# Top-k of a fused cross-attention and expert kernel: two batch groups taken first, the other two inside the first expert steps

## The chip, the cores and the metric

The kernel runs on one core of one Trainium2 chip. The metric is the device time in microseconds (us), the median of several runs.
Names of the engines: PE is the matrix engine, DVE the vector engine, ACT the scalar engine, POOL the GpSimd engine, and SP the engine that issues the DMAs of this part.

## The reference

```python
x = x + xattn(layernorm(x), ctx, ctx, bias, Wq, Wk, Wv, Wp)     # x: 64 batches x 128 tokens x 128
# expert layer, 8 experts, on xn = layernorm(x):
affinity = softmax(einsum('bsd,ed->bse', xn, gate_w)).transpose(0, 2, 1)   # batch, expert, token
gating, idx = top_k(affinity, 32)                # each expert picks 32 of the 128 tokens of each batch
x_in = xn[b, idx]
h = silu(x_in @ w_gate[e].T) * (x_in @ w_up[e].T)                # 128 -> 512
x_e = h @ w_down[e].T                                            # 512 -> 128
out = zeros.at[b, idx].add(gating * x_e)
x = x + out
```

Per batch and expert the indices of the 32 largest affinities are needed, and their values as factors.

## The kernel before

The attention fills the first 790 us. What follows is the expert layer, in which the work is cut into 4 rounds `r` of 16 batches, and each round into 8 steps `e`, one for each expert. 16 batches times 8 experts are 128 rows, so one group of 16 batches has its affinities in one tile of 128 partitions and 128 tokens (`affT[:, r, :]`).

**Routing** (`routing`, L641 to L788) runs between attention and experts: a softmax over experts, four transposes, and then the top-k on DVE. One top-k round of one group is three instructions: `max` gives the 8 largest values (L690), `max_index` their places (L694), `match_replace` strikes them out (L698). Each needs the one ahead; the semaphore `routing_chain` counts them. `max_index` and `match_replace` are two instructions in a trace (a MATCH_VALUE_LOAD ahead). 32 tokens take four top-k rounds. Before, `take(dve, k, 0, 1)` does this for group 0 alone, and `tokens(dve, 1, 0, 1)` makes its token lists `pick` and its factors `gain`: a cast, a 32x32 transpose, a scaling, a matmul on PE (`regrouped`, L705), a copy and a second transpose. Here all other engines wait.

**Gather ahead** (the first lines of each engine's part in `experts`): the rows of x for round 0 are picked by matrix products with one-hot matrices. For each of four quads `m` of 4 batches DVE compares `pick` with a ramp of numbers (`hot_rows`, L1126, into `hot_t`), PE turns the result by 8 transposes into `bk_h` (`turn`, L900), DVE copies it to `hot` (`hot_columns`, L1142), PE multiplies it four times with the high and the low half of x (`gather`, L914 and L915), and ACT copies each product into `x_in` (L1035). `hot_t` and `bk_h` exist once. Between the quads DVE does `take(dve, m, 1, R)`, one top-k round of groups 1, 2 and 3, and at the end their `tokens`.

**Expert steps** (`step` in each engine's part): 24 matmuls of 512 columns into `bk_g` and `bk_u` (`projections`, L933 to L935), silu on ACT (L1045), the product `hid_f` on DVE (`hidden`, L1152), its high half on ACT (L1052) and its low half on POOL (`hid_lo`, L1098), and 48 matmuls of 128 columns for the step before (`down`, L947 to L949); then `gated` (L1160), `y_hi` and `y_lo` (L1104), and four DMAs on SP into `y_all` (`move`, L868). In even steps a quad of the next round is prepared: DVE does `hot_rows` first of all, and PE does `turn` behind its second projection. Odd steps hold three of its gathers. `scatter_rows` (tile `back`) in even steps makes what adds the results to x a round later.

The order on each engine is written out by hand, and semaphores connect the engines. The scratch of the routing lies in `y_all`, which the moves of the round write. So PE waits for `pick_ready` in the second projection of step 0, at

```python
if isinstance(k, int) and k == 1 and base == UP:
    pe.wait_ge(pick_ready, 1)
```

and no move comes before that. Of each round, steps 0 and 1 are written out, and steps 2 to 7 are a hardware loop over pairs (`rounds`); rounds 1 and 2 are a loop too.

Of the kernel before, what the change touches and what calls it, by code (L numbers as in the profile page):

```python
# [5 lines left out]
ALU = mybir.AluOpType  # L6
ACT = mybir.ActivationFunctionType
AX = mybir.AxisListType.X
F32 = mybir.dt.float32
# [4 lines left out]
WSCALE = 16.0  # L14
# [623 lines left out]
            slots(pe, lambda t, par: [step(t, par, g) for g in range(GROUPS)])  # L638


def routing(nc, v, scratch, bk_aff, bk_idx):  # L641

# [4 lines left out]
    R = B // 16  # L647
    used = [0]
# [14 lines left out]
    top, total, share = part(B), part(B), part(B)  # L663
    shifted, weights = part(B, E), part(B, E)
    aff = part(R, 4, 4, E)
    affT = part(R, S)
    vals, idx_f, idx_g, vals_T = (part(R, CAP) for _ in range(4))
    idx = part(R, CAP).bitcast(U32)
# [14 lines left out]
    def take(dve, k, first, end):  # L683
# [12 lines left out]
        for r in range(first, end):  # L696
# [2 lines left out]
                                    in_values=affT[:, r, :], imm_value=-1.0).then_inc(chain, 1)  # L699
            count[0] += 1  # L700

    def regrouped(pe, call, first, end):

        pe.wait_ge(idx_ready, call)
        nc.tensor.matmul(bk_idx[:, CAP * first:CAP * end], regroup.rearrange("p a b c d -> p (a b c d)"),  # L705
                         flat(idx_f[:, first:end, :]), start=True, stop=True).then_inc(idx_written, 1)

    def tokens(dve, call, first, end):

        quads = slice(4 * first, 4 * end)  # L710
        dve.wait_ge(chain, count[0])
        nc.vector.tensor_copy(idx_f[:, first:end, :], idx[:, first:end, :]).then_inc(idx_ready, 1)

        done(dve, nc.vector.transpose(flat(vals_T[:, first:end, :]), flat(vals[:, first:end, :])))
        done(dve, nc.vector.tensor_scalar(flat(gain[:, quads, :]), flat(vals_T[:, first:end, :]), 1.0 / WSCALE,
                                          None, ALU.mult))
        dve.wait_ge(idx_written, call)
        done(dve, nc.vector.tensor_copy(flat(idx_g[:, first:end, :]), bk_idx[:, CAP * first:CAP * end]))

        done(dve, nc.vector.transpose(pick[:, quads, :, :].rearrange("p a b c -> p (a b c)"),  # L720
                                      flat(idx_g[:, first:end, :])))

    with nc.Block() as block:
        @block.scalar
        def _(act):
            act.wait_ge(shifted_ready, 1)
            nc.scalar.activation(weights, shifted, ACT.Exp).then_inc(exp_ready, 1)

        @block.gpsimd
        def _(pool):  # L730

            columns = ident[:, :].rearrange("p (q j c g) -> p q j c g", q=4, j=4, c=E // 4)
            for j in range(4):
                for c in range(E // 4):
                    g = nc.gpsimd.tensor_copy(regroup[:, :, j, :, c], columns[:, :, j, c, :].rearrange("p q g -> p g q"))
            g.then_inc(regroup_ready, 1)

        @block.tensor
        def _(pe):
            pe.wait_ge(aff_ready, 1)  # L740
            for r in range(R):
                m = nc.tensor.transpose(bk_aff[:, S * r:S * (r + 1)], aff[:, r, :, :, :].rearrange("p a b c -> p (a b c)"),
                                        ident[:, :])
            m.then_inc(aff_written, 1)
            pe.wait_ge(regroup_ready, 1)
            regrouped(pe, 1, 0, 1)

        @block.vector
        def _(dve):
            def over_experts(a):  # L750
                return a.rearrange("p (a b) -> p a b", b=1).to_broadcast([S, B, E])


            done(dve, nc.vector.tensor_reduce(top, logits[:, :, :], AX, ALU.max))
            nc.vector.tensor_tensor(shifted, logits[:, :, :], over_experts(top), ALU.subtract).then_inc(shifted_ready, 1)
            dve.wait_ge(exp_ready, 1)
            done(dve, nc.vector.tensor_reduce(total, weights, AX, ALU.add))
            done(dve, nc.vector.reciprocal(share, total))
            for r in range(R):
                at = slice(16 * r, 16 * (r + 1))  # L760
                a = nc.vector.tensor_tensor(
                    aff[:, r, :, :, :].rearrange("p q j e -> p j q e"),
                    weights[:, at, :].rearrange("p (j q) e -> p j q e", j=4),
                    share[:, at].rearrange("p (j q c) -> p j q c", j=4, c=1).to_broadcast([S, 4, 4, E]), ALU.mult)
            a.then_inc(aff_ready, 1)
            dve.wait_ge(aff_written, 1)
            done(dve, nc.vector.tensor_copy(flat(affT), bk_aff))
            for k in range(CAP // 8):
                take(dve, k, 0, 1)
            tokens(dve, 1, 0, 1)  # L770
    return take, regrouped, tokens


def experts(nc, v):
# [4 lines left out]
    M = 4  # L779
# [4 lines left out]
    with ExitStack() as ctx:  # L784
# [46 lines left out]
        def rounds(eng, step):  # L831


            def one(r, gather, scatter):
                step(r, 0, 0, gather, False)
                step(r, 1, 1, gather, scatter)
                with eng.Fori(2, E - 1, 2) as e:
                    step(r, e, 0, gather, False)
                    step(r, e + 1, 1, gather, False)

            one(0, R > 1, False)
            if R > 2:
                with eng.Fori(1, R - 1, 1) as r:
                    one(r, True, True)
            if R > 1:
                one(R - 1, False, True)
# [4 lines left out]
                return e // 2  # L851
            return (e - odd) // 2

        take, regrouped, tokens = routing(nc, v, y_flat[:, :].bitcast(F32), bk_u[0][:, :], bk_u[1][:, :])
        block = ctx.enter_context(nc.Block())

        @block.sync
        def _(sp):
            def move(r, e):

                sp.wait_ge(y_lo_ready, E * r + e + 1)
                sp.nop(nofuse=True)
                if e == 0:
                    if some(M * r):
                        sp.wait_ge(scatter_written, M * r)
                to = slice(CAP * (e % 4), CAP * (e % 4 + 1))
                for q in range(4):
                    sp.dma_start(y_all[to, e // 4, q, :, :, :], y[CAP * q:CAP * (q + 1), :, :, :]).then_inc(y_moved, 16)  # L868

            def store(r, m):  # L870

                sp.wait_ge(out_ready, M * r + m + 1)
                sp.nop(nofuse=True)
                b = 16 * r + 4 * m
                at = bass.ds(b, 4) if not isinstance(b, int) else slice(b, b + 4)
                sp.dma_start(out[:, at, :], x_sb[:, at, :]).then_inc(stored, 16)

            def one(r, stores):
# [12 lines left out]
        @block.tensor  # L891
        def _(pe):
# [26 lines left out]
            def projections(r, e, n, ic):  # L919
# [5 lines left out]
                for bk, written, free, base in ((bk_g, gate_written, silu_ready, 0), (bk_u, up_written, hid_f_ready, UP)):  # L925
                    if some(k - 1):
                        pe.wait_ge(free, k - 1)
                    if isinstance(k, int) and k == 1 and base == UP:
                        pe.wait_ge(pick_ready, 1)
                    at = bass.ds(base + e * I + ic * 128, 128)  # L930
                    o = bk[ic % 2][:, :]
                    hi, lo = x_in[:, par, 0, e, :], x_in[:, par, 1, e, :]
# [47 lines left out]
            def step(r, e, odd, with_gather, with_scatter):  # L980
# [7 lines left out]
                if with_gather:  # L988
                    if later and not odd:
                        scattered(r)  # L990
                    gather(r + 1, m, 2) if odd else turn(r + 1, m)
                projections(r, e, n, 2)
                if not (isinstance(n, int) and n == 0):
                    if later and not odd:
                        scattered(r)
                    down(n - 1, e - 1 if not isinstance(e, int) or e > 0 else E - 1, 1 - odd)
# [13 lines left out]
            for m in range(M):  # L1010
                for q in range(4):
                    gather(0, m, q, True)
                    if q == 1 and m < M - 1:
                        turn(0, m + 1)
            regrouped(pe, 2, 1, R)
            rounds(pe, step)

            pe.wait_ge(silu_ready, IC * E * R)
# [102 lines left out]
        def _(dve):  # L1121
# [58 lines left out]
            def step(r, e, odd, with_gather, with_scatter):  # L1180
                n = E * r + e
                m = quad_of(e, odd)
                if with_gather and not odd:
                    hot_rows(r + 1, m)
                hidden(n, 0)
                hidden(n, 1)
                if with_gather and not odd:
                    hot_columns(r + 1, m)
                hidden(n, 2)
                if not odd and not (isinstance(n, int) and n == 0):  # L1190
                    scatter_rows(M * r + m - 1)
                if not (isinstance(n, int) and n == 0):
# [4 lines left out]
                if with_scatter:  # L1197
                    add(r - 1, 0, bk_q[0])
                hidden(n, 3)
                if with_scatter:  # L1200
                    for m in range(1, M):
                        add(r - 1, m, bk_q[m])

            hot_rows(0, 0)
            for m in range(M):
                hot_columns(0, m, True)
                if m < M - 1:
                    hot_rows(0, m + 1)
                take(dve, m, 1, R)
            tokens(dve, 2, 1, R)  # L1210
            nc.vector.nop().then_inc(pick_ready, 1)
            rounds(dve, step)
            scatter_rows(M * R - 1)
            gated(E * R - 1, R - 1, E - 1)
# [36 lines left out]
```

## Time and profile before

| | us |
|---|---|
| median of 3 runs | 1128.38 |
| lowest, highest | 1127.79, 1129.33 |
| profiled execution, its own time | 1129.07 |
| its span in the trace | 1127.3 |
| PE busy | 1066.8 (95% of the span) |
| DVE busy | 888.7 (79%) |
| ACT busy | 810.8 (72%) |
| POOL busy | 683.3 (61%) |

Busy shares are means over parts with different limits. The places in time are: attention to 791 us, routing of group 0 to 804.6, gather ahead to 822.3, rounds 0 to 3 from there, at about 74 us each, and the end. A matmul's duration in the trace is longer than the distance to the next, since they are pipelined; distances between starts tell what they cost.

### The profile page before, as it was taken

How to read it: one execution, taken by the hardware profiler on the slowest of the kernel's cores; microseconds unless marked ns; L12 is line 12 of the kernel's file. 1: busy time of each engine (PE TensorE's matmuls, PEld its weight loads, DVE VectorE, ACT ScalarE, POOL GpSimd, SP SyncE). 2: the span in 40 equal slices, each digit the busy share in tenths (PEclk: the TensorE clock that was granted, in tenths of full speed). 3: DMA queues.
4: the chain of work that ended last, by engine and by line, in shares of the span. 5: the costliest groups of instructions: out<-in, count | busy, mean ns of one | idle time of the engine just before them, and what ended most of it. 6: DMA issues, size and time to landing. Idle time of an engine off the chain costs nothing. (4 is left out here: it accounts for less than half of the span.)

```text
span 1127.3 us, 46562 instructions
## 1 busy us (share of the span) xinstructions
PE 1066.8 (95%) x13640; PEld 868.2 (77%) x13640; DVE 888.7 (79%) x3847; ACT 810.8 (72%) x2407; POOL 683.3 (61%) x1155
## 2 busy tenths in 40 slices
PE   4999999999999999999999999998499999999995
PEld 3888888888888888888888888886256666666664
DVE  4898898898988988989989889887765656565553
ACT  4777778777877787787778777875366666667562
POOL 5566566565665665655656656654047767767673
PEclk9999999999999999999999999999589999999998
DMA  3765555555555555555555555555001121111112
GB/s 102 121 106 109 109 100 114 105 106 111 106 103 114 100 109 107 101 114 106 105 112 105 104 113 100 111 102 86 0 11 29 29 58 37 37 56 29 50 54 66
DMA packets 307337, 96.83 MB, mean 86 GB/s; under 512 B 284256, under 2 KB 300640, under 8 KB 307296
## 3 DMA queue, kind: packets, MB, share of 16 engines
q1 hardware_dynamic: 306432, 94.16, 41.7%
q10 hardware_dynamic: 864, 2.16, 0.5%
q8 instruction: 21, 0.34, 0.1%
q14 instruction: 20, 0.16, 0.1%
HBM read 16.58 MB, written 4.19 MB: 18 GB/s over the span
## 5 line engine op out<-in xcount | busy, mean ns | idle before, releaser
L408 ACT ACTIVATE probs<-neg,negmax 128x120 f32<-128x120 f32 x1024 | 320.3, 383 | 157.7 <-DVE negmax L430 157.6
L430 DVE CUSTOM_DVE_ANT_0 neg<-bk_s,bias_sb 128x120 f32<-128x120 f32 x1024 | 227.5, 277 | 77.3 <-PE bk_s L550 73.7
L270 POOL CAST p_parts<-probs 128x480 f16<-128x480 f32 x256 | 150.2, 587 | 135.6 <-ACT probs L408 131.8
L1098 POOL TENSOR_TENSOR hid<-hid_f,hid 128x512 f16<-128x512 f32 x128 | 167.7, 1314 | 73.9 <-ACT hid L1052 72.9
L550 PE MATMUL bk_s<-qk 64*128 64x120 f32 x2048 | 181.4, 296 | 0.5 <-DVE negmax L430 0.5
L498 DVE TENSOR_TENSOR p_parts<-probs,p_parts 128x480 f16<-128x480 f32 x256 | 177.6, 694 | 0.7 <-POOL p_parts L270 0.5
L550 PEld LDWEIGHTS bk_s<-qk 64*128 64x128 f32 x2048 | 134.2, 186 | 45.4 <-issue 45.3
L589 PE MATMUL bk_y<-wp_sb,oT 128*128 128x128 f32 x1024 | 156.3, 275 | 0.0
L1152 DVE TENSOR_TENSOR hid_f<-bk_u,silu 128x512 f32<-128x512 f32 x128 | 88.3, 690 | 85.3 <-ACT silu L1045 35.0
L378 ACT COPY qk<-bk_a 128x496 f32<-128x496 f32 x256 | 144.7, 565 | 3.3 <-PE bk_a L537 3.3
L589 PEld LDWEIGHTS bk_y<-wp_sb,oT 128*128 128x128 f32 x1024 | 134.5, 191 | 0.2 <-ACT oT L371 0.2
L280 POOL TENSOR_SCALAR vpe<-mv 128x2 f32<-128x2 f32 x69 | 30.9, 447 | 154.7 <-DVE mv L492 154.6
L565 PE MATMUL bk_o<-v_hi,pT 120*128 120x65 f16 x1024 | 122.5, 197 | 1.7 <-DMA pT<-p_parts 1.2
L566 PE MATMUL bk_o<-v_lo,pT 120*128 120x64 f16 x1024 | 120.4, 192 | 0.0
L567 PE MATMUL bk_o<-v_hi,pT 120*128 120x65 f16 x1024 | 119.8, 193 | 0.0
L565 PEld LDWEIGHTS bk_o<-v_hi,pT 120*128 120x128 f16 x1024 | 91.4, 96 | 31.3 <-DMA pT<-p_parts 1.9
L535 PE MATMUL bk_a<-xT,w_hi 128*128 128x128 f16 x512 | 112.5, 220 | 1.3 <-ACT qk L378 0.7
L537 PE MATMUL bk_a<-xT,w_hi 128*128 128x128 f16 x512 | 112.5, 220 | 0.0
L536 PE MATMUL bk_a<-xT,w_lo 128*128 128x128 f16 x512 | 112.5, 220 | 0.0
L439 DVE TENSOR_TENSOR v_lo<-bk_b,v_hi 120x256 f16<-120x256 f32 x256 | 107.1, 418 | 5.1 <-ACT v_hi L383 5.1
L466 DVE SCALAR_TENSOR_TENSOR o_sb<-bk_o,rsum 128x256 f32<-128x256 f32 x256 | 107.6, 420 | 4.5
L536 PE MATMUL bk_a<-ctx_hi,w_lo 128*128 128x120 f16 x512 | 111.0, 217 | 0.0
(161 smaller groups left out, 3399.9 us busy)
## 6 DMA issues: line engine op xcount, KB each, us to landing
y_all<-y SPq DMA_DIRECT2D x128, 64.0 KB, 2.0
wst<-ffn_w SPq DMA_DIRECT2D x64, 96.0 KB, 2.3
x_sb<-x SPq DMA_DIRECT2D x64, 64.0 KB, 2.0
pT<-p_parts SPq DMA_TRANSPOSE x256, 3.1
out<-x_sb SPq DMA_DIRECT2D x16, 256.0 KB, 2.0
ctx_f<-ctx_t SPq DMA_DIRECT2D x64, 60.0 KB, 1.9
w_f<-wqkv_t ACTq DMA_DIRECT2D x3, 512.0 KB, 5.4
wp_sb<-wp_t ACTq DMA_DIRECT2D x1, 512.0 KB, 6.2
```

What stands on the lines that cost most here:

```text
L270: pool.tensor_copy(p_parts[g][:, 0, :, 0:K], probs[g % 2][:, :, :]).then_inc(p_hi_ready, 1)
L378: nc.scalar.copy(qk[pw][:, gw, :], bk_a[:, 0:QK]).then_inc(qk_ready, 1)
L408: e = nc.scalar.activation(probs[g % 2][:, i, :], neg[g % 2][:, i, :], ACT.Exp, bias=negmax[g % 2][:, i:i + 1], scale=-1.0)
L430: r = nc.vector.tensor_tensor_reduce(out=neg[g % 2][:, i, :], in0=bk_s[i % 2][:, (i // 2) * K:(i // 2 + 1) * K], in1=bias_sb[:, :], scale= ...
L498: nc.vector.tensor_tensor(p_parts[g1][:, 1, :, 0:K], probs[g1 % 2][:, :, :], p_parts[g1][:, 0, :, 0:K], ALU.subtract).then_inc(p_lo_ready, 1)
L536: nc.tensor.matmul(out, ll, rh, start=False, stop=False)
L550: m = nc.tensor.matmul(bk_s[h][:, j * K:(j + 1) * K], qk[p1][r, g, j * S:(j + 1) * S], qk[p1][r, g, GP * S + j * K:GP * S + (j + 1) * K], ...
L565: nc.tensor.matmul(bk_o[:, i * OW:(i + 1) * OW], ph, v_hi[p2][0:K, h, :], start=True, stop=False)
L566: nc.tensor.matmul(bk_o[:, i * OW:i * OW + DH], ph, v_lo[p2][0:K, h, :], start=False, stop=False)
L567: m = nc.tensor.matmul(bk_o[:, i * OW:(i + 1) * OW], pl, v_hi[p2][0:K, h, :], start=False, stop=True)
L589: m = nc.tensor.matmul(bk_y[:, 0:D], oT[g4 % 2][:, j, :], wp_sb[:, GP * g4 + j, :], start=(g4 == 0 and j == 0), stop=(g4 == GROUPS - 1 and ...
L1098: nc.gpsimd.tensor_tensor(hid[1][par][:, ic, :], hid_f[ic % 2][:, :], hid[0][par][:, ic, :], ALU.subtract).then_inc(hid_lo_ready, 1)
```

## The change

Two groups are taken ahead in place of one (`AHEAD = 2`). Groups 2 and 3 have their twelve top-k pieces in steps 0 to 3 (three a step, each of one kind of instruction for two groups) and their token lists in step 4 (`TOKENS_STEP`). The scratch that is still needed then starts in the second half of `y_all`, which moves of experts 4 to 7 write; SP waits for `pick_ready` ahead of move 4, and PE's wait is gone. The second `regrouped` matmul goes to `bk_c`. The steps 2 to 7 of round 0 are written out.

```diff
     aff = part(R, 4, 4, E)
+    used[0] = kept
     affT = part(R, S)
+    def later_take(dve, piece):
+        k, what = divmod(piece, 3)
+        at = slice(8 * k, 8 * (k + 1))
+        dve.wait_ge(chain, count[0])
+        for r in range(ahead, R):
+            if what == 0:
+                m = nc.vector.max(vals[:, r, at], affT[:, r, :])
+            elif what == 1:
+                m = nc.vector.max_index(idx[:, r, at], vals[:, r, at], affT[:, r, :])
+            else:
+                m = nc.vector.match_replace(out=affT[:, r, :], in_to_replace=vals[:, r, at],
+                                            in_values=affT[:, r, :], imm_value=-1.0)
+            m.then_inc(chain, 1)
+        count[0] += R - ahead
...
             for k in range(CAP // 8):
-                take(dve, k, 0, 1)
-            tokens(dve, 1, 0, 1)
+                take(dve, k, 0, ahead)
+            gains(dve, 0, ahead)
+            tokens(dve, 1, 0, ahead)
...
                 step(r, 1, 1, gather, scatter)
+                if isinstance(r, int) and r == 0:
+                    for e in range(2, E):
+                        step(r, e, e % 2, gather, False)
+                    return
                 with eng.Fori(2, E - 1, 2) as e:
...
+                if isinstance(r, int) and r == 0 and e == TOKENS_STEP:
+                    sp.wait_ge(pick_ready, 1)
...
-                    if isinstance(k, int) and k == 1 and base == UP:
-                        pe.wait_ge(pick_ready, 1)
...
                 projections(r, e, n, 2)
+                if isinstance(n, int) and n == TOKENS_STEP:
+                    regrouped(pe, 2, AHEAD, R)
...
-            regrouped(pe, 2, 1, R)
             rounds(pe, step)
...
                 hidden(n, 0)
+                if early:
+                    later_take(dve, 3 * n)
+                if isinstance(n, int) and n == TOKENS_STEP:
+                    gains(dve, AHEAD, R)
                 hidden(n, 1)
...
                 hidden(n, 2)
+                if early:
+                    later_take(dve, 3 * n + 1)
...
                 hidden(n, 3)
+                if early:
+                    later_take(dve, 3 * n + 2)
+                if isinstance(n, int) and n == TOKENS_STEP:
+                    tokens(dve, 2, AHEAD, R)
+                    nc.vector.nop().then_inc(pick_ready, 1)
...
                 if m < M - 1:
                     hot_rows(0, m + 1)
-                take(dve, m, 1, R)
-            tokens(dve, 2, 1, R)
-            nc.vector.nop().then_inc(pick_ready, 1)
```

`gains` is the first half of the former `tokens` (cast, transpose, scaling).

DVE in the gather ahead, before (`hot` and `y_all` in turn are the targets of `hot_columns`; MAX, MAX_INDEX and MATCH_REPLACE are the top-k):

```order
L1142 COPY hot<-bk_h 128x1024 [waits hot_written]
L1126 TENSOR_TENSOR hot_t<-iota,pick 128x1024 [waits hot_written]
L690 MAX y_all<-y_all 128x8 x3
L694 MAX_INDEX y_all<-y_all 128x8 [waits routing_chain] x3
L698 MATCH_REPLACE y_all<-y_all 128x128 [waits routing_chain] x3
L1142 COPY y_all<-bk_h 128x1024 [waits hot_written]
L1126 TENSOR_TENSOR hot_t<-iota,pick 128x1024 [waits hot_written]
```

The same place now:

```order
L1171 COPY hot<-bk_h 128x1024 [waits hot_written]
L1155 TENSOR_TENSOR hot_t<-iota,pick 128x1024 [waits hot_written]
L1171 COPY y_all<-bk_h 128x1024 [waits hot_written]
L1155 TENSOR_TENSOR hot_t<-iota,pick 128x1024 [waits hot_written]
L1171 COPY hot<-bk_h 128x1024 [waits gather_written,hot_written]
```

The nine top-k instructions between two quads are gone, so that the copy of a quad follows the comparison directly.

DVE from the end of step 1 to the middle of step 2 of round 0, before (`hid_f` is `hidden`, `hot_t` is `hot_rows`; register instructions are left out by the dots):

```order
L1160 TENSOR_TENSOR y_f<-bk_y,gain 128x512 [waits down_written]
L1152 TENSOR_TENSOR hid_f<-bk_u,silu 128x512 [waits hid_lo_ready,up_written,silu_ready]
...
L1126 TENSOR_TENSOR hot_t<-iota,pick 128x1024
...
L1152 TENSOR_TENSOR hid_f<-bk_u,silu 128x512 [waits hid_lo_ready]
```

The same place now:

```order
L1189 TENSOR_TENSOR y_f<-bk_y,gain 128x512 [waits down_written]
L1181 TENSOR_TENSOR hid_f<-bk_u,silu 128x512 [waits hid_lo_ready,up_written,silu_ready]
L714 MATCH_REPLACE y_all<-y_all 128x128 [waits routing_chain]
L714 MATCH_REPLACE y_all<-y_all 128x128
L1155 TENSOR_TENSOR hot_t<-iota,pick 128x1024 [waits hot_written]
L1181 TENSOR_TENSOR hid_f<-bk_u,silu 128x512 [waits hid_lo_ready,up_written,silu_ready]
L710 MAX y_all<-y_all 128x8 [waits routing_chain]
L710 MAX y_all<-y_all 128x8
```

Two MATCH_REPLACE stand ahead of `hot_t`, here and once more between steps 3 and 4.

PE in step 4 of round 0 now, behind its third projection (`bk_c` is the product that regroups the token lists):

```order
L961 MATMUL bk_u<-x_in,ffn_hi 128x512 [waits hid_f_ready]
L962 MATMUL bk_u<-x_in,ffn_lo 128x512
L963 MATMUL bk_u<-x_in,ffn_hi 128x512
L722 MATMUL bk_c<-y_all 128x64 [waits idx_ready]
L975 MATMUL bk_y<-ffn_hi,hid 128x128 [waits y_f_ready,hid_lo_ready]
```

Before, that matmul (with 96 columns, for three groups) stood ahead of the first projection of step 0.

## Rows read from the trace of the kernel before

**Rows 1.** Windows: stretch, length, busy us per engine (instructions), granted clock, DMA.
```profile
804.60:824.00 19.40, 14.13 (x71) 7.88 (x72) 17.55 (x74) 11.13 (x35) 0.00 (x0) 0.50 0.01 1
848.00:900.00 52.00, 51.03 (x475) 32.88 (x474) 32.20 (x38) 35.70 (x77) 38.47 (x30) 1.00 0.13 31
```

**Rows 2.** Timeline of DVE, routing of group 0: start, duration, instruction, idle before.
```profile
798.11 0.29 DVE L690 MAX8 y_all<-y_all 128x8 f32<-128x128 f32 x1
802.57 0.18 DVE L712 CAST y_all<-y_all 128x32 f32<-128x32 uint32 x1
804.59 1.23 DVE L1126 TENSOR_TENSOR hot_t<-iota,pick 128x1024 f16<-128x1024 f32 x1 [0.54 <-PEq L723]
```

**Rows 3.** Timeline of DVE, gather ahead.
```profile
806.94 0.69 DVE L1142 COPY hot<-bk_h 128x1024 f16<-128x1024 f16 x1 [1.13 <-PE bk_h L900]
807.55 1.22 DVE L1126 TENSOR_TENSOR hot_t<-iota,pick 128x1024 f16<-128x1024 f32 x1
808.68 0.67 DVE L690 MAX8 y_all<-y_all 128x8 f32<-128x128 f32 x3
810.83 0.68 DVE L1142 COPY y_all<-bk_h 128x1024 f16<-128x1024 f16 x1
818.57 0.68 DVE L1142 COPY y_all<-bk_h 128x1024 f16<-128x1024 f16 x1
821.43 0.21 DVE L712 CAST y_all<-y_all 128x96 f32<-128x96 uint32 x1
823.26 1.23 DVE L1126 TENSOR_TENSOR hot_t<-iota,pick 128x1024 f16<-128x1024 f32 x1
```

**Rows 4.** Timeline of PE, gather ahead and start of round 0.
```profile
808.82 1.04 PE L900 MATMUL bk_h<-ident_h,hot_t 128*128 128x128 f16 x8
809.65 0.42 PE L914 MATMUL bk_y<-hot,xg_hi 128*128 128x256 f16 x1
821.69 0.74 PE L705 MATMUL bk_u<-y_all 128*128 128x96 f32 x2 [0.36 <-DVE y_all L712]
822.32 0.61 PE L933 MATMUL bk_g<-x_in,ffn_hi 128*128 128x512 f16 x1
826.65 0.61 PE L900 MATMUL bk_h<-ident_h,hot_t 128*128 128x128 f16 x8
```

**Rows 5.** Timeline of ACT, the last two copies of the gather ahead.
```profile
821.01 0.69 ACT L1035 CAST x_in<-bk_y 128x256 f16<-128x256 f32 x2
821.54 0.72 ACT L1035 CAST x_in<-bk_x 128x256 f16<-128x256 f32 x2
```

**Rows 6.** Timeline of DVE, end of step 1 and step 2 of round 0.
```profile
839.03 0.69 DVE L1152 TENSOR_TENSOR hid_f<-bk_u,silu 128x512 f32<-128x512 f32 x1 [0.88 <-PE bk_u L935]
839.64 2.10 DVE L1126 TENSOR_TENSOR hot_t<-iota,pick 128x1024 f16<-128x1024 f32 x1
842.89 0.69 DVE L1152 TENSOR_TENSOR hid_f<-bk_u,silu 128x512 f32<-128x512 f32 x1 [0.55 <-POOL hid L1098]
844.97 1.62 DVE L1126 TENSOR_TENSOR back<-iota,pick 128x1024 f32 x1
```

**Rows 7.** Timeline of POOL at the same place.
```profile
839.50 1.16 POOL L1104 TENSOR_TENSOR y<-y_f,y 128x512 f16<-128x512 f32 x1 [1.63 <-ACT y L1058]
840.62 2.14 POOL L1098 TENSOR_TENSOR hid<-hid_f,hid 128x512 f16<-128x512 f32 x1
```

**Rows 8.** Who PE waited for, 822 to 896 us: total, times, longest.
```profile
PE bk_h L900 <- DVE hot_t L1126: 1.3, 4, 0.3
```

**Rows 9.** Timeline of PE around a gather in step 3.
```profile
850.87 0.27 PE L915 MATMUL bk_x<-hot,xg_lo 128*128 128x256 f16 x1
851.08 0.39 PE L933 MATMUL bk_g<-x_in,ffn_hi 128*128 x1
```

**Rows 10.** Windows around the rise of the clock, columns as in rows 1.
```profile
825.70:825.80 0.10, 0.10 (x2) 0.10 (x1) 0.10 (x1) 0.00 (x0) 0.00 (x0) 0.50 0.00 0
825.90:826.00 0.10, 0.10 (x2) 0.00 (x0) 0.00 (x0) 0.00 (x0) 0.00 (x0) 1.00 0.00 0
```

More of the change, by code:

```diff
@@ L638, in _, with routing @@
             slots(pe, lambda t, par: [step(t, par, g) for g in range(GROUPS)])
-def routing(nc, v, scratch, bk_aff, bk_idx):
+def routing(nc, v, scratch, kept, ahead, bk_aff, bk_idx, bk_later):
     S, B, E, CAP = (v[n] for n in ("S", "B", "E", "CAP"))
@@ L700, in take, with gains @@
             count[0] += 1
+    def later_take(dve, piece):
[12 more added lines that the diff above has]
+        count[0] += R - ahead
     def regrouped(pe, call, first, end):
         pe.wait_ge(idx_ready, call)
-        nc.tensor.matmul(bk_idx[:, CAP * first:CAP * end], regroup.rearrange("p a b c d -> p (a b c d)"),
+        nc.tensor.matmul((bk_idx if call == 1 else bk_later)[:, CAP * first:CAP * end], regroup.rearrange("p a b c d -> p (a b c d)"),
                          flat(idx_f[:, first:end, :]), start=True, stop=True).then_inc(idx_written, 1)
-    def tokens(dve, call, first, end):
-        quads = slice(4 * first, 4 * end)
+    def gains(dve, first, end):
         dve.wait_ge(chain, count[0])
@@ L714, in tokens @@
         done(dve, nc.vector.transpose(flat(vals_T[:, first:end, :]), flat(vals[:, first:end, :])))
-        done(dve, nc.vector.tensor_scalar(flat(gain[:, quads, :]), flat(vals_T[:, first:end, :]), 1.0 / WSCALE,
-                                          None, ALU.mult))
+        done(dve, nc.vector.tensor_scalar(flat(gain[:, 4 * first:4 * end, :]), flat(vals_T[:, first:end, :]),
+                                          1.0 / WSCALE, None, ALU.mult))
+    def tokens(dve, call, first, end):
         dve.wait_ge(idx_written, call)
-        done(dve, nc.vector.tensor_copy(flat(idx_g[:, first:end, :]), bk_idx[:, CAP * first:CAP * end]))
-        done(dve, nc.vector.transpose(pick[:, quads, :, :].rearrange("p a b c -> p (a b c)"),
+        done(dve, nc.vector.tensor_copy(flat(idx_g[:, first:end, :]),
+                                        (bk_idx if call == 1 else bk_later)[:, CAP * first:CAP * end]))
+        done(dve, nc.vector.transpose(pick[:, 4 * first:4 * end, :, :].rearrange("p a b c -> p (a b c)"),
                                       flat(idx_g[:, first:end, :])))
@@ L745, in _ @@
             pe.wait_ge(regroup_ready, 1)
-            regrouped(pe, 1, 0, 1)
+            regrouped(pe, 1, 0, ahead)
         @block.vector
@@ L768, in _ @@
             for k in range(CAP // 8):
-                take(dve, k, 0, 1)
-            tokens(dve, 1, 0, 1)
-    return take, regrouped, tokens
+                take(dve, k, 0, ahead)
+            gains(dve, 0, ahead)
+            tokens(dve, 1, 0, ahead)
+    return later_take, regrouped, gains, tokens
 def experts(nc, v):
@@ L852, in quad_of @@
             return (e - odd) // 2
-        take, regrouped, tokens = routing(nc, v, y_flat[:, :].bitcast(F32), bk_u[0][:, :], bk_u[1][:, :])
+        AHEAD = 2
+        TOKENS_STEP = 4
+        later_take, regrouped, gains, tokens = routing(
+            nc, v, y_flat[:, :].bitcast(F32), E * M * D // 2, AHEAD, bk_u[0][:, :], bk_u[1][:, :], bk_c[:, :])
         block = ctx.enter_context(nc.Block())
@@ L1184, in step @@
                     hot_rows(r + 1, m)
+                early = isinstance(n, int) and n < TOKENS_STEP
                 hidden(n, 0)
+                if early:
+                    later_take(dve, 3 * n)
+                if isinstance(n, int) and n == TOKENS_STEP:
+                    gains(dve, AHEAD, R)
                 hidden(n, 1)
```

## The prediction

> **What bounds the kernel now.** I read the page first (PE 95% busy), then the windows of the expert part, then the timelines of DVE, PE and ACT from 798 to 827 us, then DVE and POOL side by side in round 0, and last what PE waited for. Three stretches have three different limits.
>
> In the routing of group 0 DVE alone works. Its four top-k rounds last from the first MAX8 at 798.11 to the cast at 802.57, 4.46 us or 1.115 a round, and the token lists are through when `hot_t` starts at 804.59 [rows 2].
>
> In the gather ahead DVE is full: 17.55 of 19.40 us [rows 1]. From copy to copy of `hot` it is 3.88 us (806.94, 810.83), and inside that the nine top-k instructions take from 808.68 to 810.83, 2.15 us [rows 3]. But the stretch doesn't end with DVE. It ends with ACT: the last copy into `x_in` ends at 821.54 + 0.72 = 822.26 [rows 5], and the first projection starts at 822.32 [rows 4]. DVE's token lists, which run to 823.26 [rows 3], lie beside PE's first projections and hold up nothing; PE's regrouping matmul at 821.69 is done by the same 822.32 [rows 4].
>
> In the rounds PE is the bound: 51.03 of 52 us, where DVE has 32.20 and POOL 38.47 [rows 1]. What PE waits for in round 0 is `hot_t` four times, 1.3 us together (three in round 0 and the first of round 1) [rows 8]. So what matters there is not how much DVE has to do (7 us more), but whether `hot_t` comes later.
>
> **The change, part by part.** The sum counts the start of round 0 first.
>
> Routing of two groups: in the nine instructions for three groups DVE is never idle, 2.15 / 3 = 0.717 us for one group and round [rows 3]. For two groups that is 1.43 a round. The dependence between the three kinds of instruction (1.115 a round for one group alone, [rows 2]) is shorter and hidden then. Four rounds: 4 x 1.43 = 5.73 against 4.46, +1.27. The token lists get 64 columns in place of 32; between the cast for 32 at 0.18 and that for 96 at 0.21 [rows 2, 3] there is little, four such instructions +0.1. Together +1.37. All engines wait here, so it counts in full.
>
> Gather ahead without top-k: what is left is a circle. The copy starts, `hot_t` starts 0.61 later and takes 1.22 (to 808.77), the transposes start at 808.82 and last 1.04 (to 809.86) [rows 3, 4], and 0.04 later the next copy can start, at 809.90 in place of 810.83. The circle is 2.96 us. PE has 8 transposes (0.83 from start to start of what follows [rows 4]) and 8 gather matmuls of 0.21 in it, 2.5 us; ACT has four copies at 0.53 (821.01 to 821.54 [rows 5]), 2.1 us. Neither is the limit. Three circles: the copies at 806.94 and 818.57 [rows 3] are 11.63 apart and will be 8.88. That is -2.75.
>
> From the last copy to the end of ACT's copies it is 822.26 - 818.57 = 3.69 us now. With less idle time ahead, ACT starts its last four copies behind two of the quad before; counting 0.53 each from PE's gathers I get 3.8, +0.1. Round 0 then starts 1.37 - 2.75 + 0.1 = -1.28 us, at about 821.0. DVE's last top-k round and its token lists, the other 4 us taken off it, bring nothing more, since they lay beside ACT and PE already.
>
> Round 0, moved pieces: three MAX take 0.67 and the other six 1.5 of the 2.15 us [rows 3], so a piece of two MAX is some 0.4 us, and one of two MAX_INDEX or two MATCH_REPLACE some 0.5. Most stand where DVE waits for PE, ACT or POOL: 0.55 us idle ahead of the product at 842.89 and 0.88 ahead of that at 839.03 [rows 6]. What they could delay is `hidden`, for which PE waits nowhere in this round [rows 8]. I cost these at nothing. The exception is the third piece of steps 1 and 3, which stands right ahead of `hot_t`, for which PE does wait. Without cover that is 2 x 0.5 = 1.0.
>
> But `hot_t` has cover here. Alone it takes 1.22 [rows 3]; in step 2 it takes 2.10 from 839.64 [rows 6]. POOL's `y_lo` runs from 839.50 to 840.66 with its usual 1.16, and POOL's next, `hid_lo`, takes 2.14 from 840.62 [rows 7]. That is a picture of taking turns: `hot_t` really runs from 840.66 to 841.74 and POOL behind it. If `hot_t` is asked for at 840.17 and not 839.64, it still gets its turn at 840.66, before POOL's next instruction. So 0, with 1.0 as one bound; what a lost turn costs is a rival below. The `back` comparison of step 2 has a piece ahead of it in the same way: it starts at 844.97 and takes 1.62 [rows 6], beside POOL again, and nothing of PE waits for it in round 0. Zero.
>
> The Trainium skill says the same of such pairs ("SBUF — State Buffer", Who interferes with whom): an instruction of VectorE with two inputs in SBUF and one of GpSimd that reads SBUF block each other for a whole instruction, while one with at most one SBUF input, outside the two-port modes, goes free. The trace agrees on the first half (2.10 against 1.22). By the second half the top-k pieces take no turn; no run here shows them beside POOL. By the rule the term is 0, without it it may be up to the rival's price.
>
> The regrouping matmul in step 4 now lies on PE's path. Before, from 821.69 to the next start at 822.32, it was 0.63 us for 96 columns at the half clock [rows 4]. For 64 columns at the full clock 0.63 x 64/96 / 2 = +0.21 (bounds 0.1 and 0.63). It waits for the cast behind `hidden` 0 of step 4; PE reaches it over 1 us after, so no wait is added. `gains` there may push `hidden` 1 of step 4 by 0.1 to 0.6, again for nobody.
>
> Written-out steps: in step 3 from the loop the distance from a gather matmul to the next is 0.21 where the array needs 0.11 [rows 9], a gap of 0.10; the cause isn't in the rows and may be the loop's register work. Three such pairs with 0.1 are 0.3 at least, if it is, and none if not: I take -0.2 (bounds -0.5 and +0.3, if fetching the longer code stalls somewhere). SP's new wait for `pick_ready` is ahead of move 4, which waits for the `y_lo` of step 4, in step 5, anyway; nothing.
>
> The clock: PE had the half clock (1.2 GHz) all through the gather ahead and until 825.9 [rows 1, 10], 3.6 us into the uninterrupted projections that start at 822.32. If the rise stays 3.6 us behind the start, it costs nothing. If it stays at the same moment, round 0 has 1.28 us more at half the speed, +0.64. I take +0.3.
>
> Sum: -1.28 + 0.21 + 0 - 0.2 + 0.3 = -0.97, say -1.0. On the profiled execution's own 1129.07 that is 1128.1. That one execution lay 0.69 above the median of 1128.38, so for a median I expect 1127.4. Rounds 1 to 3 and the end are the same code and are only moved.
>
> **The rivals.**
>
> (1) The stall of `hot_t` grows by the full piece: the taking of turns doesn't cover it. +1.0, so 0.0 net: 1128.4. For it: the margin rests on 0.5 us between 840.17 and 840.66. Against it: the same margin stands in step 4.
>
> (2) The full clock comes during the gather ahead. PE works 14.13 of 19.40 us there now at the half clock [rows 1]; with 2.5 of 2.96 it comes close to uninterrupted. Then transposes take 0.62 for 1.04 [rows 4], so two circles are 0.42 shorter, -0.84; the 3.6 us at the half clock in round 0 become 1.8, -1.8; and the +0.3 is gone. Together -2.9 more, 1124.5. For it: 84% instead of 73%. Against it: nearly a third of that work are transposes with gaps around them, and a pause of 1 us for ACT stands ahead of round 0.
>
> (3) Slower: `hot_t` loses its turn. If MATCH_REPLACE takes turns with POOL too, the first runs behind `y_lo` at 840.66, then `hid_lo` goes (1.02), then the second, then perhaps one more of POOL, then `hot_t` (1.08): it ends at 843.3 to 844.0 and not 841.74, so PE stands 1.5 to 2.2 us longer at the transposes of steps 2 and 4. 2 x 1.85 = +3.7, net +2.7: 1131.1. From 1.6 us on at each place the kernel is measurably slower. For it: POOL is busy 74% of the time there. Against it: MATCH_REPLACE reads one tile in SBUF, and the product `hid_f`, which does so too (its other input is `bk_u`), keeps its 0.69 from 839.03 with `y_lo` beside it [rows 6, 7].
>
> **How the numbers follow.** Forecast 0.48, rival 1 0.17, rival 2 0.22, rival 3 0.13. What a measurement of this kernel can tell from no change is about 0.2%, 2.3 us. Faster than 1126.1: rival 2 and a small tail of the forecast (a larger gain from the written-out steps), 0.28. Slower than 1130.6: most of rival 3 and a small tail, 0.14. Within: 0.58. The forecast's own range is 1126.3 to 1128.9. For 8 in 10 I take in most of rival 2 and the lower edge of rival 3: 1124.6 to 1130.5.
>
> **What would show it.** The first cast of the token lists comes 1.3 us later after the first MAX8; copies of `hot` are 2.96 us apart; round 0 starts 15.1 us after the first `hot_t`, where it is 17.7 now (804.59 to 822.32). In step 2 and 4 PE waits for `hot_t` 0.3 to 0.4 us as before. Top-k instructions beside POOL keep 0.28 us. The clock rises 3 to 5 us after the start of round 0. I would be wrong if the copies are further apart than 3.1 us, if `hot_t` in steps 2 and 4 ends over 0.5 us later after the product ahead of it, or if round 0 from its first projection to the first of round 1 is over 1 us longer than it was.

## The result, and the profile after

The changed kernel takes 1125.15 us (median of 14 runs, 1124.12 to 1127.48), the kernel before 1128.68 (14 runs beside it). The ratio is 0.9969 with an interval of 0.9961 to 0.9977: 3.5 us faster, where 1.0 was forecast. The time lies in the stated range, near its lower end, and close to that of rival 2 (1124.5), not to that of the forecast (1127.4).

The profiled execution took 1125.22 us (before 1129.07), its span is 1123.4 (1127.3). The timelines of the two, stretch by stretch (the forecast's terms beside them):

| stretch | before | after | difference | forecast |
|---|---|---|---|---|
| start to the first reduction of the routing | 791.80 | 791.28 | -0.52 | 0 |
| from there to the first `hot_t` | 12.79 | 14.30 | +1.51 | +1.37 |
| to the fourth copy of `hot` | 13.98 | 10.81 | -3.17 | -2.75 |
| to the first projection of round 0 | 3.75 | 3.68 | -0.07 | +0.1 |
| to the transposes of step 0 | 4.33 | 2.60 | -1.73 | +0.3 (clock) |
| to the transposes of step 0, round 1 | 68.52 | 68.08 | -0.44 | 0.0 |
| to the end | 232.1 | 232.6 | +0.5 | 0 |

The timeline of DVE in the gather ahead, of after, answers to [rows 3]:

```profile
807.94 0.69 DVE L1171 COPY hot<-bk_h 128x1024 f16<-128x1024 f16 x1 [1.13 <-PE bk_h L930]
808.55 1.22 DVE L1155 TENSOR_TENSOR hot_t<-iota,pick 128x1024 f16<-128x1024 f32 x1
810.89 0.69 DVE L1171 COPY y_all<-bk_h 128x1024 f16<-128x1024 f16 x1 [1.13 <-PE bk_h L930]
...
816.39 0.69 DVE L1171 COPY y_all<-bk_h 128x1024 f16<-128x1024 f16 x1 [0.71 <-PE bk_h L930]
```

The copies come 2.95 us apart, and DVE now waits 1.13 us in each circle. Ahead of the fourth it waits only 0.71: that circle took 2.54, since PE was faster. The windows of after (columns as in rows 1) show it:

```profile
813.00:814.00 1.00, 1.00 (x10) 0.91 (x9) 0.15 (x1) 0.63 (x3) 0.00 (x0) 0.50 0.00 0
815.00:816.00 1.00, 0.71 (x8) 0.40 (x8) 0.67 (x1) 1.00 (x5) 0.00 (x0) 1.00 0.00 0
819.00:820.00 1.00, 0.00 (x0) 0.00 (x0) 0.00 (x0) 1.00 (x4) 0.00 (x0) 1.00 0.07 16
821.00:822.00 1.00, 1.00 (x6) 0.44 (x5) 0.35 (x1) 0.53 (x1) 0.00 (x0) 1.00 0.00 0
```

The granted clock goes from 0.50 (1.2 GHz) to 1.00 (2.4 GHz) between 814 and 815 us, and not in round 0 as in [rows 10]. It stays there over a whole microsecond in which PE does nothing at all and only ACT works (819 to 820). The first projections, on PE's timeline, are then some 0.22 us apart; before they were 0.43 apart (822.72 to 823.14):

```profile
820.07 0.39 PE L961 MATMUL bk_g<-x_in,ffn_hi 128*128 128x512 f16 x1 [1.19 <-ACT x_in L1064]
820.30 0.38 PE L962 MATMUL bk_g<-x_in,ffn_lo 128*128 128x512 f16 x1
```

Step 2, DVE and POOL, answers to [rows 6, 7]; DVE first:

```profile
835.06 0.69 DVE L1181 TENSOR_TENSOR hid_f<-bk_u,silu 128x512 f32<-128x512 f32 x1 [0.88 <-PE bk_u L963]
...
836.00 0.28 DVE L714 MATCH_REPLACE8 y_all<-y_all 128x128 f32<-128x128 f32 x1
836.19 1.59 DVE L1155 TENSOR_TENSOR hot_t<-iota,pick 128x1024 f16<-128x1024 f32 x1
```

POOL in the same stretch:

```profile
835.53 1.16 POOL L1133 TENSOR_TENSOR y<-y_f,y 128x512 f16<-128x512 f32 x1 [1.62 <-ACT y L1087]
836.65 2.14 POOL L1127 TENSOR_TENSOR hid<-hid_f,hid 128x512 f16<-128x512 f32 x1
```

`hot_t` is asked for 0.52 us later and takes 0.51 us less. It ends 2.72 us after the start of the product ahead of it (835.06 to 837.78); before it was 2.71. MATCH_REPLACE keeps its 0.28 beside POOL, and so does MAX_INDEX at 832.00, where POOL's `hid_lo` works from 831.59 to 833.91. Two MAX beside `hid_lo` take 0.47, where two in the routing take 0.48:

```profile
832.00 0.28 DVE L712 FIND_INDEX8 y_all<-y_all 128x8 uint32<-128x128 f32 x1
...
838.30 0.47 DVE L710 MAX8 y_all<-y_all 128x8 f32<-128x128 f32 x2
```

What PE waited for from 820 to 892 us answers to [rows 8]:

```profile
PE bk_g L961 <- ACT x_in L1064: 1.2, 1, 1.2
PE bk_h L930 <- DVE hot_t L1155: 1.1, 4, 0.3
```

### The profile page after: what moved, and what is told of

It reads as the page before. It is cut to its first block and busy times, and to the rows that moved or that the text cites. A ratio compares the mean times of both kernels' runs of the same rounds, so it can differ in the third digit from the quotient of the medians.

```text
span 1123.4 us, 46204 instructions
## 1 busy us (share of the span) xinstructions
PE 1061.9 (95%) x13640; PEld 865.7 (77%) x13640; DVE 886.7 (79%) x3847; ACT 810.6 (72%) x2407; POOL 683.4 (61%) x1155
## 5 line engine op out<-in xcount | busy, mean ns | idle before, releaser
L535 PE MATMUL bk_a<-ctx_hi,w_hi 128*128 128x120 f16 x512 | 111.0, 217 | 0.0
```

The lines of the kernel that those rows point to most:

```text
L535: nc.tensor.matmul(out, lh, rh, start=True, stop=False)
```

## The experiments

Ratios are to the kernel before, run beside each. The kernel before took 1129.0 to 1129.7 in those runs, so the times of two groups of runs aren't to be set against each other without the ratio. The mean granted clock over the whole span is listed for every single execution, also where there is no trace: 0.980 for the profiled one of the kernel before, 0.984 for that of the changed kernel. It tells how long the clock was down in all, and not where.

**e1, matmuls of no use in the kernel before.**

```diff
+            def fill(n):
+                for _ in range(n):
+                    nc.tensor.matmul(bk_g[0][:, :], ffn_hi[:, 0:128], ffn_hi[:, 0:512], start=True, stop=True)
                     if q == 1 and m < M - 1:
+                        fill(1)
                         turn(0, m + 1)
+                if m < M - 1:
+                    fill(3)
```

> The kernel before, with matmuls of no use on PE in the gather ahead: one of 512 columns ahead of each turn, three behind the last gather of each quad, into bk_g, which is free there. DVE's circle stays 3.88 us. Theory C (the full clock came early in the changed kernel because PE works there nearly without a pause): the clock rises between 811 and 816 us instead of 825.9, round 0 has no stretch at half speed, and the time falls by 1.8 us, to 1126.9. Rival N (the early rise has to do with something else in the changed kernel): the clock rises as before and the time stays at 1128.7, or rises by up to 0.5 for the matmuls.

Measured: 1128.37, ratio 0.9995 (0.9986 to 1.0003). In the profile (1127.91) the clock is up at 814 and stays up:

```profile
812.00:813.00 1.00, 1.00 (x6) 0.65 (x5) 1.00 (x3) 0.23 (x1) 0.00 (x0) 0.50 0.00 0
814.00:815.00 1.00, 1.00 (x7) 0.43 (x5) 1.00 (x8) 0.75 (x3) 0.00 (x0) 1.00 0.00 0
823.00:824.00 1.00, 1.00 (x6) 0.43 (x5) 0.85 (x2) 0.60 (x1) 0.00 (x0) 1.00 0.00 0
```

Round 0 starts at 822.28 there, 0.04 from the kernel before, and its first transposes come 2.60 us later in place of 4.33:

```profile
822.28 0.39 PE L933 MATMUL bk_g<-x_in,ffn_hi 128*128 128x512 f16 x1
824.88 0.61 PE L900 MATMUL bk_h<-ident_h,hot_t 128*128 128x128 f16 x8
```

That is the 1.7 us, with nothing of the change in it. So PE's work ahead moves the clock. All 12 executions list a mean clock of 0.984 to 0.986, and the 29 of the kernel before beside them 0.980 to 0.983, so the clock was up for longer in every one of them. Yet the median fell only by 0.9, and by the ratio, which goes by runs side by side, by some 0.5 (at most 1.6 by its interval); four runs were at 1129.4 and more, with the same mean clock as the others, so another cause made them long. Theory C holds for the clock and for the profiled execution; in the times its 1.8 us aren't shown and lie outside that interval.

**e2, the circle made slow again in the changed kernel.**

```diff
                     hot_rows(0, m + 1)
+                    for i in range(11 * m, 11 * m + 11):
+                        nc.vector.max(dead[:, 8 * i:8 * i + 8], iota[:, :])
```

> The changed kernel with 11 MAX of no use on DVE (a constant tile in, a spare tile out) behind each hot_rows of the gather ahead, which make up for the 2.15 us of top-k that went. Theory C: the three circles are 3.9 us again (11.6 us together for 8.45, +3.2), the clock rises only in round 0 (+1.8), and the time is 1125.15 + 5.0 = 1130.2. Rival N: the clock rises in the gather ahead all the same, +3.2 alone, 1128.3.

Measured: 1130.5, ratio 1.0010 (1.0001 to 1.0019). By the ratios that is 4.6 us over the changed kernel; the three circles are 3.1 of it (11.59 for 8.45), which leaves 1.5 for the clock, uncertain by over 1 by the two intervals. That is the time of theory C, but in the profiled execution (1131.28, the slowest of the 11) not quite its way. The circles are 3.87 us, and the clock rose at 812.6 nevertheless; then it fell at 822.8, and round 0 ran at the half clock until 829.7:

```profile
814.00:815.00 1.00, 0.59 (x10) 0.59 (x11) 1.00 (x5) 0.90 (x4) 0.00 (x0) 1.00 0.00 0
...
824.00:829.00 5.00, 5.00 (x14) 1.79 (x13) 1.08 (x3) 1.70 (x3) 0.00 (x0) 0.50 0.00 0
```

PE stood still from 822.6 to 823.8, so the clock fell only 0.2 us after the pause ahead of round 0 had begun; PE had also waited 1.67 us in the circle ahead of it. Which of these waits made it fall isn't shown:

```profile
820.99 0.28 PE L945 MATMUL bk_x<-y_all,xg_hi 128*128 128x256 f16 x1 [1.67 <-DVE y_all L1172]
...
822.32 0.27 PE L946 MATMUL bk_x<-y_all,xg_lo 128*128 128x256 f16 x1
823.78 0.61 PE L962 MATMUL bk_g<-x_in,ffn_hi 128*128 128x512 f16 x1 [1.19 <-ACT x_in L1065]
```

So a slow circle doesn't exclude an early rise, and an early rise alone brings nothing if the clock isn't kept. Of the 11 executions seven list a mean clock of 0.979 to 0.981, like the profiled one of the kernel before, and four 0.982 or 0.983, the profiled one among them; so most of them probably went as theory C says.

**e3, group 1 back into the gather ahead.** The routing takes group 0 alone; one top-k round of group 1 stands behind each `hot_rows`, where DVE waits 1.13 us.

```diff
-        AHEAD = 2
+        AHEAD = 1
...
                 if m < M - 1:
                     hot_rows(0, m + 1)
+                take(dve, m, 1, 2)
+            gains(dve, 1, 2)
+            tokens(dve, 2, 1, 2)
+            nc.vector.nop().then_inc(pick_ready, 1)
             rounds(dve, step)
```

with `regrouped(pe, 2, 1, 2)` ahead of the rounds, PE's wait for `pick_ready` in step 0 as before, and groups 2 and 3 as in the changed kernel (their token lists are the third ones made, so SP waits for `pick_ready` at 2).

> The changed kernel, but with group 0 alone in the routing, and the four top-k rounds of group 1 in the gather ahead, one behind each hot_rows, its token lists at the end of it; groups 2 and 3 stay in steps 0 to 4. Theory F (DVE waits 1.13 us for PE in each circle, and one group's round of 1.1 us fits in): the routing is 1.4 to 1.5 us shorter, nothing else changes, 1123.7. Rival G: the dependent instructions don't fit, each circle is 0.1 to 0.3 us longer, PE pauses more and the clock rises later (up to +1.8): 1124.5 to 1126.5.

Measured: 1124.92, ratio 0.9958 (0.9945 to 0.9970). The first two circles are 2.96 and 2.85 us, the dependent instructions fit (DVE, first circle):

```profile
808.10 0.29 DVE L691 MAX8 y_all<-y_all 128x8 f32<-128x128 f32 x1
...
808.90 0.27 DVE L699 MATCH_REPLACE8 y_all<-y_all 128x128 f32<-128x128 f32 x1
809.32 0.69 DVE L1175 COPY y_all<-bk_h 128x1024 f16<-128x1024 f16 x1
```

The first projection is at 818.43, 1.64 us earlier than in the changed kernel. But the transposes of step 0 are at 822.72, where they were at 822.67. The windows say why:

```profile
817.00:818.00 1.00, 0.38 (x4) 0.27 (x2) 0.51 (x3) 1.00 (x5) 0.00 (x0) 1.00 0.06 16
818.50:819.00 0.50, 0.50 (x2) 0.14 (x3) 0.50 (x1) 0.00 (x0) 0.00 (x0) 0.72 0.00 0
819.00:822.00 3.00, 3.00 (x9) 1.07 (x8) 1.27 (x4) 0.60 (x1) 0.00 (x0) 0.50 0.00 0
```

PE waited 1.05 us for ACT's last copies, the clock fell a moment after the first projection, at 818.7, and rose at 822.1:

```profile
818.43 0.39 PE L964 MATMUL bk_g<-x_in,ffn_hi 128*128 128x512 f16 x1 [1.05 <-ACT x_in L1068]
```

Theory F was right on the circle and rival G wrong; in this execution the gain was lost again for a reason that neither had, a fall of the clock. It is the slowest of the five (1125.27). By the ratios e3 is some 1.2 us faster than the changed kernel (0.9958 for 0.9969), near the 1.4 to 1.5 of theory F, with intervals that overlap; so the fall need not be in every execution.

**e6, the pause filled.** e3 with `fill(4)` behind `regrouped(pe, 2, 1, 2)`.

> The kernel with group 1 in the gather ahead (e3), and four matmuls of no use, 512 columns each, on PE behind the last gather, where it waits for ACT (1.1 us). Theory P (in e3 that pause let the clock fall at 818.7, and this ate the shorter routing): the clock stays at the full level into round 0, 1.5 to 1.8 us less than e3, ratio 0.994 to 0.9945. Rival Q (the fall had another cause, or comes at another moment anyway): the clock falls still, the ratio stays at 0.9958 or is larger.

Measured: 1123.13 (1122.66 to 1123.17), ratio 0.9948 (0.9934 to 0.9962). That is 1.1 us less than e3 by the ratios, whose intervals overlap, and 1.8 by the medians; each of the five runs is below each of e3's. The clock stays up, and the first transposes come 2.60 us after the first projection (817.74), not 4.29:

```profile
817.70:822.00 4.30, 4.26 (x26) 2.18 (x27) 3.27 (x6) 2.07 (x4) 0.93 (x1) 1.00 0.00 2
```

What theory P says of the clock holds in this profile, and the time went the way it says, by the ratios by less than its 1.5 to 1.8 us. That the four matmuls kept the clock up rests on one profile of e3 where it fell, and on those of e6 and e11 (below) where it stayed; the changed kernel passed a like pause without them.

**e9 and e10, the changed kernel again, and with `fill(4)` behind its last gather.**

> The changed kernel once more, unchanged, beside e10 and e11. Theory C: ratio 0.997 again, most runs within 1 us and some 1 to 2.5 us above them. In its profile the clock rises between 808 and 818 us, and if it falls after that it is in the 1.2 us in which PE waits for ACT ahead of round 0. Rival N: in this execution it rises in round 0 as in the kernel before, and the time is the same 1125.

> The changed kernel with the four matmuls of no use behind the last gather alone. Theory P (the pause ahead of round 0 costs the full clock in some executions): the median is 0 to 0.5 us below that of e9 and the slow runs among them go, all within 1 us. Rival Q: no difference, or up to 0.3 us slower where they hold up the first projection.

Measured: e9 1125.10 (7 runs, 1124.46 to 1127.52), ratio 0.9964 (0.9953 to 0.9975); e10 1124.90 (5 runs, 1124.44 to 1125.29), ratio 0.9958 (0.9945 to 0.9972). In both profiles the clock rose in the gather ahead (at 813 and 814) and stayed. The medians differ by less than can be told apart. Two of the 7 runs of e9 and 3 of the 14 first ones lie 1 to 2.4 us above their median, none of the 5 of e10. That would fit a fall in the pause in some executions, but it isn't shown: with 5 of 21 such runs, five runs hold none about one time in four; none of the 5 has a profile; and their mean clock (0.983 to 0.985, where the others have 0.984 to 0.986) is hardly lower.

**e7 and e8, matmuls of no use in the routing too.** Into e6, and into the changed kernel: 11 or 14 behind the routing's transposes, 5 ahead of the first `turn`, 1 ahead of each other `turn`, 2 between quads, 4 at the end.

> e6 with more matmuls of no use: 11 in the routing while DVE does the top-k, 5 ahead of the first transposes, 1 ahead of the other transposes and 2 between quads. Theory C (what PE does ahead sets the clock): full clock from about 803 us on, the circles 2.5 us each (one or two of three were 2.9 before), 0.5 to 0.9 us less than e6, and less spread between runs. Rival R: the clock does not rise on it in time, and the added matmuls at half speed hold up the regrouping and the transposes: 1 to 3 us more than e6.

> The changed kernel with matmuls of no use in the same places (14 in the routing). Theory C: full clock from about 803 us; circles of 2.5 us, and the one to two runs in ten that were 1.5 to 2 us above the others go: median 0.5 to 1 us below the changed kernel's, ratio 0.9962, all runs within 1 us. Rival R: held up by the added matmuls, 1 to 3 us above it.

Measured: e7 1123.87 (1122.12 to 1125.09), ratio 0.9956 (0.9943 to 0.9970), not better than e6 and with more spread; e8 1123.93 (1123.72 to 1124.24), ratio 0.9955 (0.9942 to 0.9969). In e7's profile (1122.12, its fastest run) the clock is up from 798.8 and the circles are 2.73 us, where theory C had 2.5: copy, `hot_t` and the top-k round of group 1 now fill DVE without a pause, as in the third circle of e3, which took 2.73 with no matmul of no use. In e8's profile (1124.1) the clock went up at 801, down at 804.5 and up at 808, and DVE waited 1.96 us for the first transposes, 0.83 more than in the changed kernel, since five matmuls of no use at the half clock stood ahead of them. So in e7 more brings nothing over e6; e8 has a smaller ratio than the changed kernel and five runs within 0.5 us, as theory C had it, but the intervals overlap. The filling has a price of its own, and the clock can fall all the same.

**e5, the written-out steps alone.**

```diff
                 step(r, 1, 1, gather, scatter)
+                if isinstance(r, int) and r == 0:
+                    for e in range(2, E):
+                        step(r, e, e % 2, gather, False)
+                    return
```

> The kernel before with steps 2 to 7 of round 0 written out, nothing else. Theory U (the loop costs PE a little at each pair): the gaps of 0.10 at the gathers and 0.07 of the wait for hot_t go at three pairs, 0.5 us: ratio 0.9995 (1128.1 against 1128.7); the transposes of steps 2 and 4 are 17.6 us apart instead of 17.81. Rival (the smaller distances in the changed kernel come from the moved top-k or from the phase of the clock): distances stay at 17.8 and the ratio at 1.0000.

Measured: 1128.20, ratio 0.9994 (0.9985 to 1.0003). By the ratio this can't be told from nothing. The trace can: transposes of steps 2 and 4 are 17.58 us apart (841.66, 859.24) for 17.81, and from the transposes of step 0 to those of round 1 it is 67.88 for 68.52, 0.64 less, where theory U had 0.5. The wait for `hot_t` is 0.27 for 0.35:

```profile
859.24 0.62 PE L904 MATMUL bk_h<-ident_h,hot_t 128*128 128x128 f16 x8 [0.27 <-DVE hot_t L1130]
```

**e4, `hot_t` asked for too late.**

```diff
                     later_take(dve, 3 * n + 2)
+                    if odd:
+                        for i in range(6 * n, 6 * n + 6):
+                            nc.vector.max(dead[:, 8 * i:8 * i + 8], iota[:, :])
```

> The changed kernel with 6 MAX of no use (1.2 us) behind the MATCH_REPLACE ahead of hot_t in steps 2 and 4. Theory T (hot_t and POOL's instructions take turns, whoever asks first): hot_t is now asked for after y_lo has ended, so POOL's hid_lo goes first and takes its plain 1.16 us instead of 2.14, hot_t ends 1.05 us later, PE waits 1.3 us for it in both steps; 2.1 us in all, 1127.3. Rival S (the two engines share a port at a lower speed each): hid_lo keeps some 2 us, hot_t takes 1.6 us or more and ends 1.2 us later, 2.4 us in all. Rival Z (the delay isn't covered by anything in the first place): the whole 1.2 us at both places over and above what the changed kernel has, and hot_t as long as before.

Measured: 1127.50, ratio 0.9990 (0.9981 to 0.9999), about 2.4 us over the changed kernel by the ratios. DVE there:

```profile
835.73 1.25 DVE L1241 MAX8 dead<-iota 128x8 f32<-128x128 f32 x6
836.90 1.53 DVE L1156 TENSOR_TENSOR hot_t<-iota,pick 128x1024 f16<-128x1024 f32 x1
```

POOL in the same stretch:

```profile
835.08 1.16 POOL L1134 TENSOR_TENSOR y<-y_f,y 128x512 f16<-128x512 f32 x1 [1.62 <-ACT y L1088]
836.19 1.16 POOL L1128 TENSOR_TENSOR hid<-hid_f,hid 128x512 f16<-128x512 f32 x1
```

`hid_lo` has its plain 1.16 for 2.14, and `hot_t` runs from its end at 837.35 to 838.43: they take turns, and the one that asked first goes. PE waits 1.39 us at both places for 0.28, 2.2 us in all, and round 0 up to the transposes of round 1 is 2.4 us longer (70.52 for 68.08). Theory T holds to a tenth in the waits; that `hid_lo` has its plain 1.16 speaks against rival S. The 0.5 us of cover that the forecast counted on is real, and this is what lies behind it.

**e11, the same idea at the end of the kernel.** e6 with 26 such matmuls into `bk_u[0]` behind the last `down`.

> e6 with 26 matmuls of no use on PE behind the last down, where it waits 6.5 us for the last DMAs into y_all. Theory C: PE is still at the full clock for the last 32 scatter matmuls, which took 3.6 us at the half clock; 1.5 us less than e6, 1121.6, ratio 0.9935. Rival: the end is bound by DVE's adds and the stores, and only 0 to 0.5 us goes.

Measured: 1123.09 (1121.51 to 1123.33), ratio 0.9940 (0.9926 to 0.9954), against 0.9948 for e6; the intervals overlap. In the trace the 32 scatter matmuls run at the full clock (1114.32 on) and from the last `gated` to the end of the last add it is 9.65 us for 10.81 in e6, 1.16 less, where theory C had 1.5. e11 has the smallest ratio of all kernels run. Its interval lies below that of the changed kernel (0.9961 to 0.9977; 0.9953 to 0.9975 in e9 overlaps it by 0.0001), so group 1 in the circle and the filled pauses together most likely go beyond it; between e6 and e11 the times show nothing.

## Why the prediction was right and where it was not

The direction was right; the forecast was 2.5 us short. Its own range, 1126.3 to 1128.9, missed; the stated range holds the result because rival 2 was let into it. By its own steps:

- *Routing of two groups*, +1.37: it was +1.51. The top-k took 5.84 us (5.73 forecast), the token lists and the way to `hot_t` 2.14 for 2.02.
- *The circle of 2.96 us*: right to 0.01 for two of three. The third took 2.54 by the clock; with it -3.17 for -2.75. e1 shows the clock without the shorter circle.
- *ACT's last copies bound the start of round 0*: right, 3.63 us from copy to end for 3.8; PE waits 1.19 us for them, as [rows 5] let one see.
- *The clock*, +0.3: this is the step that failed. It assumed the rise in round 0 as in [rows 10]. It came in the gather ahead, at 814.9, 5.2 us ahead of the first projection and not 3 to 5 behind it; it took 0.42 off a circle and 1.73 off step 0. Against the +0.3 these are 2.4 us in the profiled pair, about what the forecast lacked. The mechanism was written down as rival 2, with its price of 2.9 and a chance of 0.22; I let "transposes with gaps around them, and a pause of 1 us" speak against it. In the two profiles of the changed kernel (the first and e9) the pause did no harm; in e3's the clock fell behind one. In all seven profiles with circles of 2.96 us and nothing added in the routing or ahead of the first transposes the rise came between 811 and 815 us. In the times the clock's part is less sure than in the traces: some 0.5 us by e1, 1.5 by e2, each uncertain by 1 us or more.
- *Moved pieces at nothing, and the cover of `hot_t`*: right. The wait of PE is 0.28 for 0.35 (e5, with no piece moved, has 0.27), and e4 shows where the cover ends. The rule of the Trainium skill ("SBUF — State Buffer", Who interferes with whom) that I weighed there is borne out in both halves now: MAX_INDEX and MATCH_REPLACE kept 0.28 beside POOL and a pair of MAX its 0.47, and `hot_t` and `hid_lo` took turns. Rivals 1 and 3 fall.
- *Regrouping on PE's path*, +0.21: 857.17 to 857.34, +0.17. That the two agree is in part luck: the 0.63 us from which it was worked out end with ACT's last copy at 822.26 [rows 5], for which PE had to wait anyway, so they are no price of the matmul.
- *Written-out steps*, -0.2: -0.64 in e5, beyond my bound of -0.5. I had only the gaps at the gathers in it (0.3) and not the shorter wait for `hot_t` (0.2); the rest, some 0.1, has no source here.
- *Rounds 1 to 3 and the end only moved*: from the transposes of round 1 to the last `gated` it was 218.84 us for 218.39, but 218.39 again in e9, the same kernel, so these 0.45 us belong to the one execution. From there to the end of the last add it was 10.81 for 10.57: the clock, down while PE waits for the last DMAs, was back at 1122.8 before, inside the last scatter matmuls, and now not before the end of the kernel. The attention ended 0.5 us earlier; such a difference of up to 1.35 us is there between all these profiles (790.7 to 792.0) and belongs to no change.

What stays open: why the clock rose in e2's slow circles in the profiled execution and not in those of the kernel before or of e5, and what the runs 1 to 2 us above the others did. Each profile shows one execution. The kernel before itself differs here: 10 of the 55 executions beside the experiments list a mean clock of 0.983 or 0.984 and the others 0.980 or 0.981, and in the group beside e1 the six with 0.983 are the six fastest of 29 (1127.56 to 1128.06). So it too has the clock up for longer now and then.

## What to carry to other kernels

When work is taken off one engine's chain, look not only at what becomes the bound but at what TensorE does in the stretch: if it now works with hardly a pause, the granted clock may rise earlier, and where PE is the bound the gain is up to half of the stretch that ran at the half clock (here 1.73 of the 3.6 us in round 0). Before anything is built on it, look at the next pause: the profiled execution of e3 won 1.6 us ahead of round 0 and lost it to a fall of the clock behind a pause of 1.05 us; with four matmuls of no use in the pause (e6) the clock stayed up. And look at the times of many executions beside the trace of one: e1's trace shows 1.7 us, its times some 0.5. A comparison on DVE that takes turns with an instruction of POOL has a moment until which asking later is free and behind which it costs a whole instruction of POOL; read both engines' timelines side by side to see on which side a moved piece falls.

## What the runs showed of the hardware

- The granted clock fell at 818.7 us in e3, 0.3 us after work had started again behind a pause of 1.05 us, and came back 3.4 us later; in the changed kernel, in e9 and in e4 a pause of 1.19 us was passed at the full clock. So a pause of about 1 us can cost nothing or 1.7 us (4.29 for 2.60 from the first projection to the first transposes).
- A chain of dependent top-k instructions for one group of 128 rows (MAX, MAX_INDEX, MATCH_REPLACE on 128 values) takes 1.11 us a round; two groups in turn take 1.43 us, three 2.15.
- The CAST of `gains`, which reads one tile, took 0.54 us beside POOL, whose `hid_lo` ended at 856.37, for 0.20 in the routing (803.44):

```profile
855.88 0.54 DVE L728 CAST y_all<-y_all 128x64 f32<-128x64 uint32 x1
```
